# Token blocks in steps of three beats, one beat later, in an attention and mixture-of-experts kernel

## What was changed

Pairs of blocks run through their steps one beat later: `block_up` at beats 3, 6, 9, 12, 15 instead of 2, 5, 8, 11, 14, and the inner layer one beat after it, `block_down` two beats after it. The fifth pair's inner layer moves to beat 0 and its `block_down` to beat 1 of the next iteration. On VectorE a beat's row maxima come ahead of the inner layer (before: behind it), and also ahead of the routing's `choose` and `count_chosen`, of `hidden_shared(n, 0)` and of `split_max(n, 0)`. The uses of bank `M` stand in a new order: the second shared product at beat 4 instead of 6, the value projection at 7 instead of 4, the attention rows at 5 and 6 instead of 5 and 7, queries and keys at 8 and 9 instead of 8 and 10, the transposed maxima at 10 instead of 9, x at 12 instead of 13, `base` at 13 instead of 12. SyncE issues the first half of the next group's stacked queries and keys ahead of the block loads.

```diff
@@ M_USES
-                (("rk", r), r < GROUPS), (("v", n), n < GROUPS), (("oN", 2 * f), f >= 0),
-                (("su", 4 * n + 1), n < GROUPS), (("oN", 2 * f + 1), f >= 0), (("q", p), p < GROUPS),
-                (("mT", NC * n), n < GROUPS), (("k", p), p < GROUPS), (("onT", f), f >= 0),
-                (("base", f), 0 <= f < GROUPS - 1), (("xT", l), l < GROUPS), (("su", 4 * n + 2), n < GROUPS),
+                (("rk", r), r < GROUPS), (("su", 4 * n + 1), n < GROUPS), (("oN", 2 * f), f >= 0),
+                (("oN", 2 * f + 1), f >= 0), (("v", n), n < GROUPS), (("q", p), p < GROUPS),
+                (("k", p), p < GROUPS), (("mT", NC * n), n < GROUPS), (("onT", f), f >= 0),
+                (("xT", l), l < GROUPS), (("base", f), 0 <= f < GROUPS - 1), (("su", 4 * n + 2), n < GROUPS),
@@ the beats of a pair of blocks (the last group keeps its own, with steps of two)
         def up_at(a):
-            return (2, 4, 6, 8, 10) if a == LAST else (2, 5, 8, 11, 14)
+            return (2, 4, 6, 8, 10) if a == LAST else (3, 6, 9, 12, 15)
+
+        def hidden_at(a):
+            return (3, 5, 7, 9, 11) if a == LAST else (4, 7, 10, 13)
 
         def turn_at(a):
-            return (3, 5, 7, 9, 11) if a == LAST else (3, 6, 9, 12, 15)
+
+            return (3, 5, 7, 9) if a == LAST else (5, 8, 11, 14)
+
+        def turned_at(a):
+            return (4, 6, 8, 10) if a == LAST else (6, 9, 12, 15)
 
         def down_at(a):
-            return (4, 6, 8, 10, 12) if a == LAST else (4, 7, 10, 13)
+            return (4, 6, 8, 10, 12) if a == LAST else (5, 8, 11, 14)
...
@@ SyncE
                 if n < GROUPS:
                     rows_of_max(n, 0)
-                    if n == 0:
+                    if p < GROUPS:
                         stack(p, 0)
                     load_blocks(n, 0, PER - 2)
                     experts = experts_of(n)
                     load_weights(n, 0, experts)
-                    if 0 < n and p < GROUPS:
-                        stack(p, 0)
...
@@ VectorE
-                    if b == 3 and own:
-                        hidden_shared(n, 0)
...
-                    if pairs and b in turn_at(a):
-                        hidden_blocks(NP * a + turn_at(a).index(b))
                     if own:
                         row_maxima(n, b)
-                    if b == 5:
+                    if b == 0 and 0 <= f < LAST:
+                        hidden_blocks(NP * a - 1)
+                    if pairs and b in hidden_at(a):
+                        hidden_blocks(NP * a + hidden_at(a).index(b))
+                    if b == 1 and r < GROUPS:
+                        choose(r)
+                    if b == 2 and own:
+                        hidden_shared(n, 0)
+                    if b == 2 and r < GROUPS:
+                        count_chosen(r)
+                    if b == 8 and own:
+                        split_max(n, 0)
+                    if b == 6:
...
@@ TensorE
                     if own:
                         mask_scores(n, b)
+                    if pairs and b in up_at(a)[:1]:
+                        block_up(a, 0)
+                    if pairs and b in down_at(a)[:1] and a < LAST:
+                        block_tokens(a, 1)
+                        block_down(a, 0)
...
-                    if b in (2, 6, 14, 15) and own:
-                        shared_up(n, (2, 6, 14, 15).index(b))
+                    if b in (2, 4, 14, 15) and own:
+                        shared_up(n, (2, 4, 14, 15).index(b))
...
-                    if b == 4 and own:
+                    if b in (5, 6) and finish:
+                        attention_rows(f, b - 5)
+                    if b == 7 and own:
                         project_v(n)
-                    if b in (5, 7) and finish:
-                        attention_rows(f, b // 2 - 2)
-                    if b in (8, 10) and p < GROUPS:
-                        project_qk(p, b // 2 - 4)
-                    if b == 9 and own:
+                    if b in (8, 9) and p < GROUPS:
+                        project_qk(p, b - 8)
+                    if b == 10 and own:
                         transpose_max(n, 0)
...
-                    if b == 0:
-                        if 0 <= f < LAST:
-                            block_down(f, NP - 1)
+                    if b == 1 and 0 <= f < LAST:
+                        block_down(f, NP - 1)
                     if b == 1 and pairs:
                         block_tokens(a, 0)
-                    if pairs and b in down_at(a):
+                    if pairs and b in turn_at(a)[1:] and a < LAST:
+                        block_tokens(a, turn_at(a).index(b) + 1)
+                    if pairs and b in down_at(a) and (a == LAST or b != down_at(a)[0]):
                         block_down(a, down_at(a).index(b))
-                    if pairs and b in up_at(a):
+                    if pairs and b in up_at(a)[1:]:
                         block_up(a, up_at(a).index(b))
-                    if pairs and b in turn_at(a):
-                        q = turn_at(a).index(b)
-                        if q < NP - 1:
-                            block_tokens(a, q + 1)
...
```

More of the change, by code:

```diff
@@ L252, in program @@
         GATE = 3
-        TABLE, TABLE_PARTS = 21, 5
+        TABLE, TABLE_AT = 21, {5:(0,),6:(1,),8:(2,),9:(3,4)}
         META = 4
@@ L322, in up_at @@
         def up_at(a):
-            return (2, 4, 6, 8, 10) if a == LAST else (2, 5, 8, 11, 14)
+            return (2, 4, 6, 8, 10) if a == LAST else (3, 6, 9, 12, 15)
+        def hidden_at(a):
+            return (3, 5, 7, 9, 11) if a == LAST else (4, 7, 10, 13)
         def turn_at(a):
-            return (3, 5, 7, 9, 11) if a == LAST else (3, 6, 9, 12, 15)
+            return (3, 5, 7, 9) if a == LAST else (5, 8, 11, 14)
+        def turned_at(a):
+            return (4, 6, 8, 10) if a == LAST else (6, 9, 12, 15)
         def down_at(a):
-            return (4, 6, 8, 10, 12) if a == LAST else (4, 7, 10, 13)
+            return (4, 6, 8, 10, 12) if a == LAST else (5, 8, 11, 14)
         def out_at(a):
-            return (5, 7, 9, 11, 13) if a == LAST else (5, 8, 11, 14)
+            return (5, 7, 9, 11, 13) if a == LAST else (6, 9, 12, 15)
         def send_at(a):
-            return (6, 8, 10, 12, 14) if a == LAST else (9, 10, 12, 15)
+            return (6, 8, 10, 12, 14) if a == LAST else (9, 11, 13, 15)
         def lg_bank(r):
@@ L610, in _ @@
                 for b in range(BEATS):
-                    if b == 11 and 0 < n and l < GROUPS:
+                    if b == 10 and 0 < n and l < GROUPS:
                         inverse_deviation(l)
@@ L614, in _ @@
                         mask(a, b)
-                    if b == 2 and 0 <= f < LAST:
+                    if b == 2 and 0 < n and p < GROUPS:
+                        x_lo(p)
+                    if b == 3 and 0 <= f < LAST:
                         send_results(f, NP - 1)
-                    if b == 3 and 0 < n and p < GROUPS:
-                        x_lo(p)
                     if b == 4 and finish:
@@ L769, in _ @@
                 for b in range(BEATS):
-                    if pairs and b in turn_at(a):
-                        tanh_blocks(NP * a + turn_at(a).index(b))
-                    if pairs and b in down_at(a):
-                        q = down_at(a).index(b)
-                        if q < NP - 1:
-                            copy_tokens(NP * a + q + 1)
+                    if b == 0 and 0 <= f < LAST:
+                        tanh_blocks(NP * a - 1)
+                    if pairs and b in hidden_at(a):
+                        tanh_blocks(NP * a + hidden_at(a).index(b))
+                    if pairs and b in turned_at(a):
+                        copy_tokens(NP * a + turned_at(a).index(b) + 1)
                     if pairs and b in out_at(a):
                         copy_result(NP * a + out_at(a).index(b))
-                    if b == 1 and 0 <= f < LAST:
+                    if b == 2 and 0 <= f < LAST:
                         copy_result(NP * a - 1)
@@ L794, in _ @@
                         copy_max(a, 1)
-                    if b in (2, 6, 14, 15) and own:
[L796 to L801, removed]
-                    if b in (8, 10) and p < GROUPS:
-                        qk_rounded(p, b // 2 - 4)
+                    if b in (2, 4, 14, 15) and own:
+                        tanh_shared(n, (2, 4, 14, 15).index(b))
+                    if b == 4 and r < GROUPS:
+                        exp_gap(r)
+                    if b == 7 and own:
+                        copy_v(n)
+                    if b in (8, 9) and p < GROUPS:
+                        qk_rounded(p, b - 8)
                     if n == 0 and b == 12:
                         halve_w2()
-                    if b == 9 and own:
+                    if b == 10 and own:
                         copy_max(n, 0)
@@ L809, in _ @@
                         copy_columns(f)
-                    if b == 13 and l < GROUPS:
+                    if b == 12 and l < GROUPS:
```

(45 more changed lines are left out.)

## The computation

```python
xn = _layernorm(x)
q, k, v = (heads(xn @ W.T + b) for W, b in ((Wq, bq), (Wk, bk), (Wv, bv)))
scores = where(causal, einsum('bhqd,bhkd->bhqk', q, k) / sqrt(8), -inf)
attn_out = merge(softmax(scores) @ v) @ Wo.T + bo
probs = softmax(xn @ w_router)
top_vals, top_idx = top_k(probs, 2)
gates = top_vals / sum(top_vals)                       # per token, for its two experts
y = silu(xn @ w1[e]) * (xn @ w3[e]) @ w2[e]            # only the two chosen e count
ffn_out = sum over the two chosen e of gates * y[e] + silu(xn @ sw1) * (xn @ sw3) @ sw2
return x + attn_out + ffn_out
```

## Where the time went without the edit

| | before |
|---|---|
| median of 3 runs | 920.65 us (917.51 to 925.19) |
| the profiled execution, own time / span | 921.41 / 919.7 us |
| TensorE matmul busy | 819.2 us (89%) |
| VectorE busy | 650.8 us (71%) |
| GpSimd busy | 511.7 us (56%) |
| ScalarE busy | 440.1 us (48%) |
| granted TensorE clock, mean | 0.944 |
| chain that ended last, by engine | TensorE 60%, VectorE 26%, ScalarE 4%, issue 4%, GpSimd 3% |

### Profiler output for the unedited kernel

How to read it: one execution, slowest core, us unless ns; L and a number is a source line. 1 busy time by engine, 2 the same in 40 slices (tenths; PEclk the granted TensorE clock), 3 DMA queues, 4 the chain that set the end, 5 groups by cost and what they waited for, 6 DMA issues and landing times.

```text
span 919.7 us, 22949 instructions
## 1 busy us (share of the span) xinstructions
PE 819.2 (89%) x8280; PEld 666.3 (72%) x8280; DVE 650.8 (71%) x1898; ACT 440.1 (48%) x760; POOL 511.7 (56%) x628
## 2 busy tenths in 40 slices
PE   4788989999989999999989999999989999989983
PEld 3667767778767777778767777778767777777762
DVE  6876767776786777867787777877786666656434
ACT  4213544555545554545545555555545554544540
POOL 3771747566574757557474756557474354444551
PEclk9556999999999999999999999999999999999997
DMA  4827373645637374555557375555567274564515
GB/s 115 224 81 211 112 219 110 178 130 158 195 105 206 126 224 147 163 177 160 185 145 221 121 203 166 157 184 159 156 158 222 93 195 128 148 190 118 163 59 149
DMA packets 126688, 146.25 MB, mean 159 GB/s; under 512 B 16303, under 2 KB 89141, under 8 KB 126576
## 3 DMA queue, kind: packets, MB, share of 16 engines
q1 hardware_dynamic: 117360, 127.84, 48.1%
q0 software_dynamic: 9216, 16.94, 5.7%
HBM read 94.21 MB, written 28.48 MB: 133 GB/s over the span
## 4 chain that ended last, share of the span: by engine, by line
PE 60%; DVE 26%; issue 4%; ACT 4%; POOL 3%; DMA 1%; SPq 1%; DVEq 0%; POOLq 0%; ACTq 0%
PE Bk L1393 13%; PE A L1277 8%; PE Sc L1284 8%; PE Bk L1407 7%; DVE mx L995 6%; DVE bhid L1024 5%; DVE bhid L1027 5%; PE Y L1314 4%; ACT bhid L716 3%; DVE mx L994 3%; PE M L1361 3%; PE M L1223 2%; PE Y L1317 2%; PE M L1176 2%; PE M L1178 2%
## 5 line engine op out<-in xcount | busy, mean ns | idle before, releaser
L552 POOL TENSOR_SCALAR_AFFINE_SELECT pt<-pt 128x512 f32<-128x512 f32 x256 | 165.3, 646 | 300.4 <-ACT pt L691 299.1
L691 ACT ACTIVATE pt<-A 128x768 f32<-128x768 f32 x256 | 207.7, 811 | 115.5 <-PE A L1277 113.7
L994 DVE TENSOR_REDUCE mx<-Sc 128x2 f32<-128x256 f32 x248 | 104.6, 422 | 129.1 <-PE Sc L1284 126.3
L536 POOL DMA_INDIRECT ychoice<-ysb,yidx x160 | 159.1, 994 | 40.1 <-issue 40.1
L995 DVE TENSOR_REDUCE mx<-Sc 128x2 f32<-128x512 f32 x248 | 168.8, 681 | 0.0
L1277 PE MATMUL A<-qst,kst 32*128 32x256 f32 x1024 | 129.6, 329 | 39.3 <-DVE mx L995 37.9
L1393 PE MATMUL Bk<-xgT,wblk 128*128 128x128 f32 x1280 | 156.5, 275 | 1.1 <-ACT xgT L710 0.7
L1393 PEld LDWEIGHTS Bk<-xgT,wblk 128*128 128x128 f32 x1280 | 150.8, 192 | 3.2 <-issue 1.0
L1277 PEld LDWEIGHTS A<-qst,kst 32*128 32x128 f32 x1024 | 78.4, 185 | 86.0 <-issue 66.5
L1284 PE MATMUL Sc<-later,ident_r 128*128 128x256 f32 x496 | 129.0, 343 | 0.0
L1270 PE MATMUL Sc<-kst,qst 32*128 32x256 f32 x992 | 128.0, 336 | 1.1 <-DVE mx L995 1.1
(11 more groups left out here) (210 smaller groups left out, 1315.8 us busy)
## 6 DMA issues: line engine op xcount, KB each, us to landing
wblk<-wall SPq DMA_DIRECT2D x160, 384.0 KB
xgb<-byexp SPq DMA_DIRECT2D x160, 65.0 KB
qst<-qkhi SPq DMA_DIRECT2D x64, 128.0 KB
kst<-qkhi SPq DMA_DIRECT2D x64, 128.0 KB
yl<-ychoice SPq DMA_DIRECT2D x26, 256.0 KB, 4.4
qst<-qklo SPq DMA_DIRECT2D x32, 128.0 KB
kst<-qklo SPq DMA_DIRECT2D x32, 128.0 KB
res<-in_L_attn_x SPq DMA_DIRECT2D x16, 256.0 KB, 3.3
```

The lines of the kernel that those rows point to most:

```text
L536: nc.gpsimd.indirect_dma_start(out=ychoice[:], in_=ysb[k % 2][:, u, :], in_offset=None, out_offset=bass.IndirectOffsetOnAxis(ap=yidx[n % 2 ...
L552: nc.gpsimd.affine_select(out=diag, in_=diag, compare_op=ALU.is_ge, fill=0.0, base=0, pattern=[[0, 2], [0, 2], [1, P]], channel_multiplier ...
L691: nc.scalar.activation(pt[:, p % SLOTS], A[:, :, 0:3 * P], ACT.Exp, scale=SCALE).then_inc(exp_done, 1)
L994: nc.vector.reduce_max(own[:, QT * s, j0:j0 + 2], sc[:, :, 0:P], AX.X).then_inc(max_done, 1)
```

## Forecast, written ahead of the run

TensorE was taken to bound the fifteen two-group iterations; each would fall from 50.72 to about 49.5 us, 1.2 us less, times fifteen 18 us, giving 902 us, with a range of 886 to 918.

## On the chip

Run time went down by 5.3%.

| | before | after |
|---|---|---|
| median | 922.92 us (4 runs) | 873.01 us (4 runs, 871.8 to 873.84) |
| ratio, 95% interval | | 0.9474 (0.9437 to 0.9512) |
| the profiled execution's span | 919.7 us | 870.0 us |
| TensorE matmul busy | 819.2 us (89%) | 807.3 us (93%) |
| VectorE busy | 650.8 us (71%) | 665.2 us (76%) |

A forecast was written before the change was run, and what follows sets the result against it.

The forecast's parts named there:

- TensorE as the limit: In the fifteen iterations that work on two groups at once, TensorE sets the pace; one such iteration lasts 50.72 us.
- the wait for maxima behind the inner layer: At beats 3, 9 and 15, putting the maxima first takes the inner layer's 1.4 us off the path to the scores.
- some 2.15 us that the maxima need from scores to scores: At beats 4, 7 and 10, TensorE's 1.7 to 2.3 us of work between scores must cover about 2.15 us for maxima.
- the waits that would be left: Waiting expected at beats 4, 7, 10 and 5 and for bank M, leaving an iteration of about 49.5 us.
- TensorE's own work at 47 us: In one two-group iteration, TensorE's work adds up to about 47 us, so at most some 3.7 us can be saved.
- 0.3 to 0.5 us of waiting in each of beats 4, 7 and 10: These beats become short on TensorE, so each waits 0.3 to 0.5 us for the maxima.
- about 0.5 us at beat 5: The transposes now come straight after the scores and wait about 0.5 us for the inner layer.
- 0.4 us for bank M: Bank M adds perhaps 0.4 us to an iteration.
- The way to the other side: Routing at beat 4 delays maxima and inner layer; beats 4 to 6 wait over 2.5 us more; about 935 us; slower, 0.14.

## Review

### Why the prediction had the direction and not the size

**The main cause.** TensorE does the same work in both kernels, 47.7 us in an ordinary iteration, and sets the pace; the change took away its waits for VectorE. In the fifteen iterations that hold two groups its idle time fell from 60.2 to 23.3 us. Most of that is the place of the row maxima, for which the next scores wait: they no longer stand behind the inner layer of the experts (two products, 1.4 us). With only that order undone in the changed kernel, one run took 910.2 us instead of 873.0, the waits for maxima were 52.3 us instead of 9.7, and TensorE's idle time in the fifteen iterations was back at 61.9 us.

**A wait that the inner layer did not cause.** Before, an ordinary iteration waited 2.52 us for maxima in four places. Three of them, 1.97 us, stood behind the inner layer, at beats 15, 3 and 9. The fourth is behind beat 1 (VectorE, then TensorE in the kernel before):

```profile
445.94 0.42 DVE L994 TENSOR_REDUCE mx<-Sc 128x2 f32<-128x256 f32 x1 [1.37 <-PE Sc L1284]
446.28 0.68 DVE L995 TENSOR_REDUCE mx<-Sc 128x2 f32<-128x512 f32 x1
```

```profile
447.11 0.38 PE L1277 MATMUL A<-qst,kst 32*128 32x256 f32 x2 [0.55 <-DVE mx L995]
```

Here VectorE was idle and started as soon as the scores were there; the beat held too little work for TensorE to hide the maxima. The change moved the last product of the fifth pair of blocks into this beat, and the wait is gone. It is gone too in the changed kernel with the inner layer ahead of the maxima, so this part of the gain belongs to the new spread of the products.

**What makes it possible.** Neither the maxima's place nor the new order of the shared PSUM bank M pays alone. With the maxima first and nothing else, the kernel took 1060 us (one run): the transposes in the same beat, which need the inner layer, waited 89.5 us. With the blocks a beat later and the maxima first, but the uses of bank M in their old order, it took 921.15 us, as long as before: two beats were too short to hide the maxima, and products waited for bank M up to 1.0 us. With the new order of bank M alone it took 953 us. The whole change with only the maxima's place undone, at 910.2 us, was still 11 us faster than before, though not by shorter waits: in its fifteen iterations TensorE was busy 11.2 us less (707.8 instead of 719.0). Three falls of the clock instead of six make some 4.5 us of that; the rest is open. No run took out the new order of SyncE's loads or the new beats of the routing tables. Before, the longest wait of TensorE that is put down to a load inside the fifteen iterations is one of 1.1 us, so the loads had little to give there directly.

**What the prediction had right.** TensorE as the limit; the wait for maxima behind the inner layer as the main thing that goes; some 2.15 us that the maxima need from scores to scores.

**The step that failed: the waits that would be left.** The prediction put TensorE's own work at 47 us, 3.7 us under the length of an iteration, and charged the new arrangement 0.3 to 0.5 us of waiting in each of beats 4, 7 and 10, about 0.5 us at beat 5 and 0.4 us for bank M. These terms are 1.8 to 2.4 us and give 48.8 to 49.4 us; it wrote 49.5. Measured are 48.6 us: 47.7 of work and 0.9 of idle time. There is a wait of 0.32 us behind beat 7 and two of 0.23 us in and behind beat 3, but none behind beats 4 and 10, and none is put down to bank M (only in the three iterations that build the routing tables do products still wait there, up to 1.3 us). At beat 5 the inner layer was done at 386.64 us, just as the transposes needed it: they began at 386.69. So the waits were put 0.9 to 1.5 us too high and the work 0.7 us too low, which partly cancel by luck. An ordinary iteration gained 2.1 us and not 1.2, which makes some 31 us over fifteen instead of 18.

**Two terms that were missing.** The remaining 17 of the 48.6 us that the fifteen iterations gained have two sources. The first is the clock. Before, in six of the fifteen iterations TensorE's granted clock fell for 3.4 us to 1.2 GHz, which made such an iteration about 1.5 us longer at the same number of matmuls (52.27 against 50.72 us); after, it stayed at 2.4 GHz through all of them once it had come up. That is some 9 of the 11.7 us by which TensorE's busy time fell. The stretches of 0.97 stood in the profile before, and the prediction gave them no term. That shorter waits keep the clock up is not shown: no run changed the clock alone, each kernel was traced in one execution, and the run with the inner layer ahead again had as much idle time as before and half the falls (61.9 us and three, against 60.2 us and six). The second is that one ordinary iteration stood for all fifteen. The first of them gained 5.8 us, those that also build the routing tables 2.6 to 3.6 us, and the last three, which had waited more than the ordinary ones, 3.9 to 4.7 us each, the clock's share included.

**The way to the other side** was that routing on VectorE at beat 4 would delay the maxima and the kernel would take 935 us. It didn't: there routing ended at 383.92, and the maxima began at 384.29, when the scores were there.

### What to carry to other kernels

In a hand-placed software pipeline, put on each engine first what the busiest engine waits for next, and give the other consumer of that engine a step more of slack in the same change: the first alone cost 139 us here, where the whole change gained 50. A shared buffer with a fixed order of uses belongs to the schedule; when the work moves, its releases move too. Look also for steps in which the busiest engine has too little work to cover a wait, whatever stands behind it. When the profile shows stretches at a lower granted clock, give them a term in the sum, and don't let one iteration stand for all.

### What the runs showed of the hardware

TensorE's clock fell to half without a long pause. In the kernel before it did so at 390.9 us, and it was back at 394.3 us; TensorE's timeline there (start us, duration us; brackets: idle before), with a line of the next iteration, and then the stretch of the fall:

```profile
389.23 0.39 PE L1277 MATMUL A<-qst,kst 32*128 32x256 f32 x2 [0.79 <-DVE mx L995]
...
390.83 1.99 PE L1407 MATMUL Bk<-wblk,bhid 128*128 128x128 f32 x8
392.76 1.08 PE L1314 MATMUL Y<-pt,va 128*32 128x256 f32 x8
...
443.10 1.14 PE L1407 MATMUL Bk<-wblk,bhid 128*128 128x128 f32 x8
```

```profile
390.91:394.33 3.42, 3.42 (x29) 2.35 (x28) 1.34 (x13) 1.10 (x3) 1.06 (x2) 0.50 1.08 346
```

The same eight matmuls of L1407 take 1.14 us in the next iteration, at the full clock, against 1.99 us here; the longest pause in the iteration ahead was 0.79 us. Of the six falls in the fifteen iterations only the first, at 121 us, came right after a longer wait (2.6 us). A longer pause did not always bring a fall: after one of 1.21 us that ended at 469.92 us the clock stayed at 1.00 until 599 us. With the maxima first alone, where the waits for the inner layer reach 2.4 us, the clock is 0.88 over the fifteen iterations. The Trainium skill, on the page "TensorE: Matmul & The Clock Gate", section "A second HAM failure mode: psum-queue depth-cycling", tells of a kernel whose frequent small idle times between groups of matmuls make the clock go back and forth between its two levels; the trace of the kernel before agrees in that its fall at 390.9 us came after pauses of at most 0.79 us.
